# Low-rank part of the up-projection: tiles 2 to 10 merged into the weights instead of added per tile

**Profile.** How to read it: one execution, slowest core, us unless ns; L and a number is a source line. 1 busy time by engine, 2 the same in 40 slices (tenths; PEclk the granted TensorE clock), 3 DMA queues, 4 the chain that set the end, 5 groups by cost and what they waited for, 6 DMA issues and landing times.

```text
span 315.4 us, 6969 instructions
## 1 busy us (share of the span) xinstructions
PE 307.6 (98%) x2583; PEld 242.6 (77%) x2583; DVE 214.3 (68%) x766; ACT 124.7 (40%) x203; POOL 134.7 (43%) x132
## 2 busy tenths in 40 slices
PE   8999899999999999999999999999899999999996
PEld 4877688979777786878788688878678768687885
DVE  7995857745696968387796828798685673462544
ACT  3555434225325351624415162636526265642000
POOL 2633751406124182565214134648687212794000
PEclk9999999999999999999999999999999999999999
DMA  7958292202610622093072107313622000220122
GB/s 254 359 188 129 62 182 78 68 0 57 112 37 23 120 54 67 15 185 109 2 118 53 36 3 120 94 59 78 129 70 67 4 4 0 69 66 2 67 102 101
DMA packets 15561, 26.33 MB, mean 83 GB/s; under 512 B 2292, under 2 KB 3412, under 8 KB 15528
## 3 DMA queue, kind: packets, MB, share of 16 engines
q1 hardware_dynamic: 15528, 25.89, 33.9%
HBM read 16.63 MB, written 2.10 MB: 59 GB/s over the span
## 4 chain that ended last, share of the span: by engine, by line
PE 91%; DVE 4%; DMA 2%; SPq 1%; issue 1%; ACT 1%; DVEq 0%
PE bank L713 37%; PE bank L822 19%; PE bank_pair L790 5%; PE bank_pair L601 4%; PE bank_pair L602 4%; PE bank_pair L603 4%; PE bank_pair L777 3%; PE bank_pair L741 2%; PE bank_pair L774 2%; PE bank_pair L794 2%; PE bank_pair L748 2%; PE bank L722 2%; PE bank_pair L634 1%; DMA ust<-g 1%; SPq L520 1%
## 5 line engine op out<-in xcount | busy, mean ns | idle before, releaser
L713 PE MATMUL bank<-xsplit,w 64*128 64x512 f32 x1056 | 139.2, 392 | 0.0
L713 PEld LDWEIGHTS bank<-xsplit,w 64*128 64x128 f32 x1056 | 103.1, 185 | 13.4 <-issue 1.1
L1122 DVE CUSTOM_DVE_ANT_0 bank_pair<-bank_pair,mask 128x256 f32<-128x256 f32 (+1 forms) x256 | 82.8, 391 | 28.9 <-PE bank_pair L741 27.6
L1257 POOL TENSOR_SCALAR_AFFINE_SELECT p<-p 128x512 f32<-128x512 f32 (+1 forms) x48 | 37.9, 793 | 102.9 <-ACT p L966 102.7
L966 ACT ACTIVATE p<-bank_pair 128x1024 f32<-128x1024 f32 x48 | 48.3, 1025 | 58.7 <-PE bank_pair L774 57.4
L822 PE MATMUL bank<-w,xsplit 64*128 64x512 f32 x336 | 41.9, 390 | 0.3 <-PE bank L822 0.3
L1209 POOL TENSOR_TENSOR w<-raw,w 128x512 fp32r<-128x512 f32 x22 | 28.3, 1293 | 21.6 <-ACT w L876 21.3
L822 PEld LDWEIGHTS bank<-w,xsplit 64*128 64x128 f32 x336 | 32.2, 185 | 6.8 <-issue 1.5
L1122 DVE DVE_READ_ACCUMULATOR2_ANT rowmax<- 128x1 f32 x256 | 35.8, 140 | 0.0
L948 ACT ACTIVATE g<-bank 128x512 f32<-128x512 f32 x22 | 13.2, 598 | 49.8 <-PE bank L722 49.8
L1103 DVE SCALAR_TENSOR_TENSOR g<-g,bank 128x512 f32<-128x512 f32 x22 | 15.1, 685 | 15.2 <-ACT g L948 15.2
(11 more groups left out here) (122 smaller groups left out, 415.4 us busy)
## 6 DMA issues: line engine op xcount, KB each, us to landing
stack<-qsplit SPq DMA_DIRECT2D x48, 128.0 KB, 4.5
raw<-in_w13T SPq DMA_DIRECT2D x22, 256.0 KB, 4.7
raw<-in_w2T SPq DMA_DIRECT2D x11, 256.0 KB, 2.8
g<-in_x SPq DMA_DIRECT2D x8, 256.0 KB, 4.3
raw<-in_xT SPq DMA_DIRECT2D x8, 256.0 KB, 2.8
outT<-p SPq DMA_DIRECT2D x7, 256.0 KB, 2.0
raw<-in_wq SPq DMA_DIRECT2D x4, 256.0 KB, 4.6
stack<-mrow SPq DMA_DIRECT2D x64, 4.0 KB
```

Source lines behind the costliest of these rows:

```text
L713: mm = pe.matmul(bank[2 * half + w][:, :], w13[rows, t % 2, w, w_part, c * P:(c + 1) * P], x_parts(c, half)[m_part][rows], start=not strai ...
L1122: last = nc.vector.tensor_tensor_reduce(out=scores, in0=scores, in1=m, scale=1.0, scalar=-3.0e38, op0=ALU.add, op1=ALU.max, accum_out=out)
L1257: nc.gpsimd.affine_select(out=v, in_=v, compare_op=ALU.is_ge, fill=0.0, base=0, pattern=[[0, nh], [1, P]], channel_multiplier=-1).then_inc ...
```

**Timings so far.**

- time, median of 3: 317.18 us (316.54 to 317.37)
- profiled execution, its own time: 317.15 us
- its span in the profile: 315.4 us
- TensorE busy: 307.6 us (98%), 2583 matmuls
- VectorE busy: 214.3 us (68%)
- ScalarE busy: 124.7 us (40%)
- GpSimd busy: 134.7 us (43%)
- DMA queue q1: 25.89 MB, 33.9% of 16 engines
- TensorE share of the chain that ended last: 91%

**Task.**

```python
def _lora_linear(x, w, a, b):
    base = einsum('bsd,od->bso', x, w)
    low = einsum('bsr,or->bso', einsum('bsd,rd->bsr', x, a), b)   # rank 16
    return base + low * 2.0
h1 = _lora_linear(x, w1, lora_A1, lora_B1)     # 512 -> 1376
h3 = _lora_linear(x, w3, lora_A3, lora_B3)
g = silu(h1) * h3
ffn = _lora_linear(g, w2, lora_A2, lora_B2)    # 1376 -> 512
out = x + attention(xn) * silu(ffn)            # x: 4 x 256 tokens, xn = layernorm(x)
```

**Change tried.** Tiles 0 and 1 of the up-projection keep the addition from the rows of u. For tiles 2 to 10 a new step `wa` is made ten times: for a pair of tiles and one half of the 512 input rows, TensorE multiplies the split rows of A (`la`, a new weight) by `lora_b`, into a pair of banks, and VectorE adds twice that to the raw tiles of w1 and w3, before ScalarE and GpSimd split them. The pair of matmuls with `ust` is left out for these tiles. The raw weight tile is laid out by weight first, and the raw tiles of a pair are loaded in the order of the merges. Further: GpSimd waits, once in every slot, until VectorE has split the maxima (`m_ready`); the keys of the second half are moved after the rows of u instead of between them; the first score group comes one group later in the first slot; the first wq tile is split earlier and the third w13 tile's low part waits for the layer norm; two w2 merges come later; and the last output tile is cut in 384 and 128 columns instead of 256 and 256. Semaphore and buffer declarations, and the loads of A, are left out below.

```diff
...
-MERGE_IN = {0: (8, 7), 1: (9, 1), 2: (12, 1), 3: (12, 6), 4: (13, 7), 5: (14, 7)}
+MERGE_IN = {0: (9, 7), 1: (11, 1), 2: (12, 1), 3: (12, 6), 4: (13, 7), 5: (14, 7)}
+
+DIRECT = 2
+
+UP_MERGE_IN = {(1, 0): (0, 6), (1, 1): (0, 8), (2, 0): (2, 1), (2, 1): (2, 7), (3, 0): (3, 7), (3, 1): (5, 1),
+               (4, 0): (7, 7), (4, 1): (8, 8), (5, 0): (10, 1), (5, 1): (10, 12)}
 MAX_AT, MROW_AT, PV_AT, EXP_AT = (0, 3, 5), 11, 9, (9, 11, 12)
...
     _, half, d, piece = step
-    n = HALF // pieces(half, d)
-    return slice(piece * n, (piece + 1) * n)
+    if pieces(half, d) == 1:
+        return slice(0, HALF)
+    return slice(HALF - P, HALF) if piece else slice(0, HALF - P)
...
+
+def up_pair(pair):
+
+    return [t for t in (2 * pair, 2 * pair + 1) if t < HT]
...
     steps = [("bn", 0), ("bn", 1), ("stats", 0), ("ln", 0), ("xn", 0), ("xn", 1), ("bn", 2), ("bn", 3), ("w", "wkv", 0),
-             ("xt", 0), ("xt", 1), ("bridge",), ("stats", 1), ("ln", 1), ("xn", 2), ("xn", 3),
-             ("w", "wq", 0), ("w", "wq", 1), ("head", 0, 0), ("xlo", 0), ("xlo", 1),
+             ("w", "wq", 0), ("xt", 0), ("xt", 1), ("bridge",), ("stats", 1), ("ln", 1), ("xn", 2), ("xn", 3),
+             ("w", "wq", 1), ("head", 0, 0), ("xlo", 0), ("xlo", 1),
              ("xt", 2), ("xt", 3), ("head", 0, 1), ("head", 1, 0), ("xlo", 2), ("xlo", 3), ("head", 1, 1),
...
         steps += hidden(i)
-    steps += [("xt", 4), ("xt", 5), ("xt", 6), ("xt", 7)] + [("xlo", i) for i in range(4, 8)] + [("lora", 1)]
+    steps += [("xt", 4), ("xt", 5), ("xt", 6), ("xt", 7)] + [("xlo", i) for i in range(4, 8)] + [("lora", 1), ("w", "la", 0)]
     for i in (8, 9, 10, 11):
...
             if a < UNITS:
-                steps += [("max", a, n) for n in range(3) if MAX_AT[n] == k]
+                steps += [("max", a, n) for n in range(3) if MAX_AT[n] + (s == 0 and n == 0) == k]
                 steps += [("mrow", a)] if MROW_AT == k else []
...
             steps += [("ba", kk) for kk in MERGE_IN if MERGE_IN[kk] == (s, k)]
+            steps += [("wa", *which) for which in UP_MERGE_IN if UP_MERGE_IN[which] == (s, k)]
             if (s, k) in ((0, 6), (1, 3)):
...
     for step in steps:
-        if step[0] == "w":
+        if step[0] == "w" and not (step[1] == "w13" and step[2] >= 2 * DIRECT):
             loads[step] = [step]
+        elif step[0] == "wa":
+            loads[step] = [("w", "w13", 2 * t + step[2]) for t in up_pair(step[1])]
         elif step[0] == "fin" and step[3] == 0:
...
             t, h = i // 2, i % 2
-            return w13[:, t % 2, :, part, 2 * h * P:2 * (h + 1) * P].rearrange("p w (c m) -> p c w m", c=2)
+            return w13[:, t % 2, :, part, 2 * h * P:2 * (h + 1) * P]
...
             if entry[1] == "w13":
-                return tile.rearrange("p (c w m) -> p c w m", c=2, w=2)
+                return tile.rearrange("p (w c) -> p w c", w=2)
             return tile
...
                 cols = slice(half * HALF, (half + 1) * HALF)
+                def move_keys():
+                    sp.wait_ge(k_ready, half + 1)
+                    sp.dma_start(kst[UPPER:UPPER + EXP_ROWS, cols].bitcast(F32),
+                                 kst[0:EXP_ROWS, cols].bitcast(F32)).then_inc(k_moved[half], 16)
+
...
                     if part == 1:
-                        sp.wait_ge(k_ready, half + 1)
-                        sp.dma_start(kst[UPPER:UPPER + EXP_ROWS, cols].bitcast(F32),
-                                     kst[0:EXP_ROWS, cols].bitcast(F32)).then_inc(k_moved[half], 16)
+                        if half == 0:
+                            move_keys()
                         sp.wait_ge(u_lo, half + 1)
...
                                      u_part(part)[w * RANK:(w + 1) * RANK]).then_inc(u_moved[half], 16)
+                if half == 1:
+                    move_keys()
...
                                  y[:, d, cols]).then_inc(y_out[d], 16)
-                if kind == "w2":
+                if kind in ("w", "w2"):
                     load_raw(raw_no[step] + RAW_RING)
-                elif kind != "ba":
+                elif kind == "fin":
                     for entry in loads.get(step, []):
...
+            def wa(step):
+
+                _, pair, piece = step
+                tiles = up_pair(pair)
+                n = len(tiles) * P
+                take_bank(step)
+                pe.wait_ge(la_lo, 2)
+                part = [tiles[-1] in range(*p) for p in LORA_TILES].index(True)
+                pe.wait_ge(lora_lo, 2 * part + 2)
+                for c in range(2):
+                    d0 = (2 * piece + c) * P
+                    for e, rows in enumerate(LORA_HALVES):
+                        out = aux(step, e)[:, 0:2 * n].rearrange("p (t c m) -> p t c m", c=2, m=P)[:, :, c, :]
+                        mm = pe.matmul(out, la[rows, d0:d0 + P], lora_b[rows, tiles[0]:tiles[-1] + 1, :],
+                                       start=True, stop=True)
+                mm.then_inc(aux_filled, 1)
+
...
                                        x_parts(c, half)[m_part][rows],
-                                       start=not straight and (c, w_part, m_part) == (0, 0, 0), stop=False)
-                if straight and c == DT - 1:
+                                       start=not straight and (c, w_part, m_part) == (0, 0, 0),
+                                       stop=t >= DIRECT and straight and (c, w_part) == (DT - 1, 1))
+                if t < DIRECT and straight and c == DT - 1:
                     if t == 0:
...
                 n = raw_no[step]
-                act.wait_ge(raw_in[n % RAW_RING], 16 * (n // RAW_RING + 1))
                 _, name, i = step
+                if name == "w13" and i >= 2 * DIRECT:
+                    act.wait_ge(up_merged, up_merge_no[i] + 1)
+                else:
+                    act.wait_ge(raw_in[n % RAW_RING], 16 * (n // RAW_RING + 1))
                 if name == "w13" and i >= 4:
...
                     wait_filled(act, ("exp", UNITS - 1, 2))
-                if name == "lora2":
+                if name == "la":
+                    nc.scalar.copy(la[0:WIDE_ROWS, :], split_src(step)[0:WIDE_ROWS, :]).then_inc(w_hi, 1)
+                elif name == "lora2":
                     c0, c1 = LORA2_COLS[i]
...
                             in1=raw[:, n % RAW_RING, :], op0=ALU.mult, op1=ALU.add).then_inc(merged, 1)
+                elif kind == "wa":
+                    _, pair, piece = step
+                    wait_filled(dve, step)
+                    tiles = up_pair(pair)
+                    for j, t in enumerate(tiles):
+                        n = raw_no["w", "w13", 2 * t + piece]
+                        whole = raw[:, n % RAW_RING, :].rearrange("p (w c) -> p w c", w=2)
+                        dve.wait_ge(raw_in[n % RAW_RING], 16 * (n // RAW_RING + 1))
+                        nc.vector.scalar_tensor_tensor(
+                            out=whole, in0=aux_both(step)[:, :, j * 2 * P:(j + 1) * 2 * P], scalar=LORA_SCALE, in1=whole,
+                            op0=ALU.mult, op1=ALU.add).then_inc(up_merged, 1)
                 elif kind == "qevict" or kind == "q" and step[1] >= 2:
...
                         subtract_rows(lora_b[rows, t0:t1], b_raw[rows, t0:t1])
+                elif kind == "w" and step[1] == "la":
+                    pool.wait_ge(w_hi, split_no[step] + 1)
+                    for half in range(2):
+                        r0 = half * UPPER + 2 * RANK
+                        settle()
+                        rows_la[0] += 1
+                        nc.gpsimd.tensor_tensor(la[r0:r0 + RANK, :], split_src(step)[r0:r0 + RANK, :],
+                                                la[r0:r0 + RANK, :].bitcast(F32), ALU.subtract).then_inc(la_lo, 1)
+                        settle()
                 elif kind == "w" and step[1] == "lora2":
...
                         pool.wait_ge(xn_ready, 2)
+                    if step == ("w", "w13", 2):
+                        pool.wait_ge(xn_ready, 8)
                     if step[1] == "wq" and step[2] < 2:
...
                     split_low(step)
+                elif kind == "max":
+                    _, u, k = step
+                    if k == 2:
+
+                        pool.wait_ge(m_ready, u + 1)
                 elif kind == "exp":
...
     w13 = np.stack([padded(np.asarray(w).T, DIM, HT * P) for w in (L0_ffn_w1, L0_ffn_w3)])
-    w13 = w13.reshape(2, 2, 2, P, HT, P).transpose(4, 1, 3, 2, 0, 5).reshape(2 * HT, P, 4 * P)
+    w13 = w13.reshape(2, 2, 2, P, HT, P).transpose(4, 1, 3, 0, 2, 5).reshape(2 * HT, P, 4 * P)
     wq = np.asarray(L0_attn_wq).reshape(DT, P, 4, 4, 2, HDIM).transpose(2, 1, 0, 4, 5, 3).reshape(4, P, DT * P)
...
     B13 = np.concatenate([padded(b1, UPPER, HT * P), b3]).reshape(WIDE_ROWS, HT, P)
+    A13 = np.concatenate([padded(np.concatenate([np.asarray(L0_ffn_lora_A1)] * 3), UPPER, DIM)]
+                         + [np.asarray(L0_ffn_lora_A3)] * 3)
```

(29 more changed lines are left out.)

**Predicted.** TensorE, busy 98% of the span, was taken as the bound. Stream -1.7, two waits -1.2 and one new wait +0.8 sum to -2.1 us, so 315.1 us, range 313.2 to 317.0, with chance 0.74 of faster.

**Effect.** The edit saved 0.7% of the run time.

The changed kernel takes 315.09 us (median of 6 runs, 314.35 to 315.76) against 317.06 us of the kernel before in the same runs. The ratio is 0.993, with a 95% interval of 0.9904 to 0.9956: 2.2 us faster by the ratio. The forecast was 315.1 us. The profiled execution took 315.76 us, with a span of 314.0 us.

A forecast was written before the change was run, and what follows sets the result against it.

The forecast's parts named there:

- two waits at the start: TensorE's waits for the rows of u (0.9 us) and the first queries (0.5 us): should mostly go, about 1.2 us together.
- shorter stream: TensorE's own stream: 18 low-rank pairs removed, 4.1 us, ten merges added, 2.4 us; 1.7 us shorter.
- payback: VectorE's 18 more additions hold banks that shifted scores may need; one TensorE wait allowed, 0.8 us given back.
- wait for the rows of u: TensorE's 0.9 us wait: claimed to shrink because the key transfer no longer stands between the rows.
- wait for the first queries: TensorE's 0.5 us wait: claimed to be covered by the later score group.
- cut of the last tile: New cut of the last output tile: counted as nothing.

**Why the total was right and three of its steps were not.**

The forecast was 315.1 us, made of a stream of TensorE shorter by 1.7 us, two waits at the start shorter by 1.2 us, and 0.8 us given back to VectorE. Measured are 315.09 us, 0.993 of the kernel before, 2.2 us less. The main cause is twofold: GpSimd's wait for the split maxima, worth 0.95 us when added alone, and the merges (TensorE's products of A and `lora_b`, which VectorE adds to the raw weights), worth 0.7 us alone. The forecast held only the merges. Below, the middle is TensorE's time from the first transposition of the maxima to the first matmul of the output projection, 247.50 us before and 245.42 us after.

**The shorter stream: right in its price, and worth less than half of it.** A low-rank pair was put at 0.23 us and a merge at 0.24 us, -1.7 us in all. In the trace, from start to start, the 36 low-rank matmuls left out took 4.39 us, and the ten merges took 1.85 us in the middle and 0.49 us ahead of it: -2.05 us. With the merges alone, every other edit put back, the kernel took 316.75 us, 0.9979 of before (0.9968 to 0.9989): -0.7 us. Taking the merges out of the changed kernel left 0.9955 against 0.993, some 0.8 us, with overlapping intervals. The forecast for stream and payback together, -0.9 us, is near that, but both terms were put too small.

**The payback: too small, and at other places.** One wait of 0.8 us for a merge's additions at the shifted scores was allowed for. In the kernel with the merges alone the middle was 0.40 us shorter where TensorE's stream in it was 2.47 us shorter. About 1.0 us of the difference is idle time of TensorE (1.12 us in the middle before, 2.08 us with the merges), in waits of 0.2 to 0.4 us: for a merge's additions ahead of the product with the values, for VectorE's `g` behind the transposed maxima, for ScalarE's `p` ahead of a merge. The wait at the shifted scores grew by less than 0.1 us. The other 1.1 us is spread over starts that follow each other later without idle time, most of it at the up-projection's groups; its cause stays open.

**GpSimd's wait: put at nothing, and by the medians the larger part of the gain.** The forecast gave it no term and no reason. Added alone to the kernel before, it took the time to 316.48 us, 0.997 (0.9955 to 0.9984): -0.95 us; taken out of the changed kernel, it left 316.58 us, 0.9969 (0.9954 to 0.9984). Its interval and that of the merges overlap, so which of the two is larger is not settled. The mechanism shows in the trace of the kernel before: the two instructions that split the maxima, 0.175 us each at the median, took 0.60 and 1.21 us where a subtraction of GpSimd ran, and ended with it; the addition to w2 came late by that, and TensorE stood for 0.81 us. With GpSimd's wait alone the longest of the 32 such instructions took 0.178 us, TensorE did not stand there, and the middle was 0.91 us shorter. The rows for this were in the trace; the forecast read the wait of 0.8 us as what an addition costs, where it was what GpSimd cost the split ahead of the addition.

The Trainium skill, SBUF — State Buffer, section "Who interferes with whom", says that VectorE and GpSimd share one pair of ports as an exclusive lock, for which a VectorE operation contends if it is in a two-port mode, or if it has two inputs in SBUF while the GpSimd instruction reads SBUF; the one that comes second blocks until the first is done. By that rule the second of the two split instructions, with both inputs in SBUF, has to last until the subtraction ends, and the trace agrees: 221.66 + 1.21 against 221.55 + 1.28. The rule also leaves out additions with one input in PSUM, and the trace agrees there: after the change two of them from 220.67 took 1.28 us with a GpSimd subtraction beside them from 220.84, which took 1.28 us itself; neither is more than elsewhere.

**The two waits at the start: 1.2 us forecast, 0.3 us in the profiled execution.** The wait for the rows of u was to shrink because the key transfer no longer stands between them. It stayed 0.9 us: the last of these transfers was issued 0.5 us earlier (35.72 against 36.21 us) but landed after 4.0 instead of 3.2 us. The wait for the first queries was to be covered by the later score group. It fell from 0.5 to 0.2 us, and a start later by 0.27 us took that back. From the beginning to the first transposition of the maxima the kernel gained nothing: 42.57 against 43.10 us, 0.49 us of it two merges.

One execution says little here, as the two waits shift where the order at the start is unchanged: with GpSimd's wait added alone they were 0.4 and 1.0 us instead of 0.9 and 0.5. Their sum was 0.6 to 1.4 us in the profiles of four kernels with the old order of the start, and 0 to 1.1 us in those of four with the new one. With the merges taken out of the changed kernel both were gone, and the first transposition came at 41.61 us, 0.97 us earlier than before; with the merges in, no profile has it earlier than 42.29 us. A load of w13 that is issued right ahead of the last six transfers comes with the merges, but it does not settle the matter: in four other kernels with that load the slowest transfer landed in 2.3 to 3.2 us, and the kernel before had 3.2 us without it. What the new order is worth stays open.

**The cut of the last tile: put at nothing, and a loss of 0.15 us.** From the first matmul of the output projection to the end it is 25.33 to 25.37 us in the profiles of four kernels with the old cut and 25.49 to 25.52 us in those of four with the new one.

So the total came out by luck: a gain that was put at nothing (0.95 us) stood in for most of a gain at the start (1.2 us) that the changed kernel's profile does not show. Merges and wait together, without the other edits, took 315.54 us, 0.9947 (0.9931 to 0.9963), which is the sum of the two; the remaining 0.17% to the changed kernel, about 0.5 us, are inside the intervals and are not assigned. One piece of it can be seen in the profiles: with the two w2 merges at their old places a merge's additions and those of a w2 merge followed each other on VectorE and held TensorE for 0.37 us, and in the changed kernel, where they come later, that wait is gone.

**What to carry to other kernels.**

Matmuls taken from a busy TensorE are not time saved until the engine that gets the work in exchange has been looked at: here about 2 us of stream became 0.7 us, with 18 additions of 0.683 us put on a VectorE that was busy for 68%. When a row names the instruction that was waited for, look at what ran just ahead of it on that engine: a short instruction far above its median, ending together with one of another engine, may be the cause, and an order between the two, which here cost nothing, tests it. A sum that comes out right is no proof of its terms; run them apart.

**What was not expected of the hardware.**

A 0.175 us instruction of VectorE on 16 columns took up to 1.21 us beside a GpSimd subtraction of 1.28 us, and a wait of GpSimd once in every slot was worth 0.95 us in 317 us. In the last tile 128-column matmuls start 0.11 us apart, nearly as far as those of 256 columns (0.12 us), so the narrower cut nearly doubles the price of a column there. The tile's 24 matmuls take 2.8 us from the first start to the last in the kernel before (309.28 to 312.03) and 3.3 us in the changed one (307.74 to 311.02). From the changed kernel:

```profile
310.80 0.27 PE L635 MATMUL bank_pair<-wq_s,stack 128*128 128x128 f32 x1
310.90 0.28 PE L636 MATMUL bank_pair<-wq_s,stack 128*128 128x128 f32 x1
311.02 0.28 PE L637 MATMUL bank_pair<-wq_s,stack 128*128 128x128 f32 x1
```
